# The third mixture of experts as an unrolled pipeline with paired experts and GpSimd additions

## The diff under test

The stage is written anew. The hardware loops become unrolled code of 17 turns, in which each engine works on group n and finishes group n-1. Experts go in pairs. The first layers of a pair use the two halves of the array's rows (the transposed tokens stand twice in `xt`), and their second layers the two halves of its columns, so that one [128 x 384] tile holds both outputs. The third layer of a pair is one [128 x 128] matrix for each sample, giving both experts' unweighted outputs side by side; VectorE multiplies them by the shares straight from PSUM, and GpSimd adds the two pairs and then the two halves. VectorE adds the shared network with all biases, and the state. The matmuls with `pick` are gone, the first layers' biases move to ScalarE's relu and the gate's to VectorE, normalising is done for four groups at once, and the four transposes of the shares become one. The diff without its declarations and without VectorE's routing and normalising (the same operations, in functions `normalise`, `scores`, `softmax`, `best`, `choose`, `shares`):

```diff
+        H1, H2, P, SH, misc, turn_bank = psum[0:2], psum[2], psum[3:5], psum[5], psum[6], psum[7]
...
+            def hidden(n, p):
+                pe.wait_ge(xt_ready, n + 1)
+                if n + p >= 1:
+                    pe.wait_ge(r1_ready, 5 * n + 3 * p)
+                for i in range(2):
+                    rows = slice(64 * i, 64 * i + 64)
+                    mm = pe.matmul(H1[i][:, 0:TG], w1[rows, 1 + p, :], xt[rows, n % 2, :], start=True, stop=True)
+                mm.then_inc(h1_done, 1)
...
+            def second(n, k):
+                if 3 * n + k >= 1:
+                    pe.wait_ge(r2_ready, 3 * n + k)
+                pe.wait_ge(r1_ready, 5 * n + (2, 3, 5)[k])
+                if k == SHARED:
+                    mm = pe.matmul(H2[:, 0:TG], w2s[:], r1[0:64, 4, :], start=True, stop=True)
+                else:
+                    for i in range(2):
+                        mm = pe.matmul(H2[64 * i:64 * i + 64, 0:TG], w2p[:, k + i, :], r1[:, k + i, :], start=True, stop=True,
+                                       skip_group_check=True)
+                mm.then_inc(h2_done, 1)
+
+            def out(n, k):
+                pe.wait_ge(r2_ready, 3 * n + k + 1)
...
+                for s in range(G):
+                    if k == SHARED:
+                        mm = pe.matmul(SH[0:T, E * s:E * s + E], r2[:, k, T * s:T * s + T], w3s[:], start=(s == 0), stop=False,
+                                       skip_group_check=True)
+                    else:
+                        mm = pe.matmul(P[k // 2][0:T, 128 * s:128 * s + 128], r2[:, k, T * s:T * s + T], w3p[:, k // 2, :],
+                                       start=True, stop=True)
+                mm.then_inc(out_done, 1)
...
+            for n in range(NG + 1):
+                now, last = live(n), live(n - 1)
+                if now:
+                    hidden(n, 0)
+                if last:
+                    second(n - 1, SECOND)
+                    out(n - 1, FIRST)
+                if now:
+                    hidden_shared(n)
+                if live(n + 1):
+                    turn(n + 1)
+                if now:
+                    second(n, FIRST)
+                if last:
+                    out(n - 1, SHARED)
+                    turn_shares(n - 1)
+                if now:
+                    hidden(n, 1)
+                if live(n + 1):
+                    logits(n + 1)
+                if last:
+                    out(n - 1, SECOND)
+                if now:
+                    second(n, SHARED)
+                if last:
+                    bias(n - 1)
...
+            for n in range(NG + 1):
+                now, last = live(n), live(n - 1)
+                if now:
+                    relu(n, 0)
+                    exponential(2 * n + 1)
+                if last:
+                    relu_second(n - 1, SECOND)
+                if now:
+                    relu_shared(n)
+                if live(n + 1):
+                    keep_turned(n + 1)
+                if now:
+                    relu_second(n, FIRST)
+                if last:
+                    keep_shares(n - 1)
+                if now:
+                    relu(n, 1)
+                    exponential(2 * n + 2)
+                    relu_second(n, SHARED)
+                if n % Q == 1 and n // Q + 1 < NG // Q:
+                    deviation(n // Q + 1)
+
+        @block.gpsimd
+        def _(pool):
+            for n in range(NG):
+                pool.wait_ge(prod_ready, 2 * n + 2)
+                pool.tensor_tensor(tmp[:, 0], tmp[:, 0], tmp[:, 1], ALU.add).then_inc(paired, 1)
+                pool.wait_ge(paired, n + 1)
+                if n >= 1:
+                    pool.wait_ge(h_ready, n)
+                pool.tensor_tensor(acc[:], tmp[:, 0, :, 0], tmp[:, 0, :, 1], ALU.add).then_inc(gated, 1)
...
+            def weigh(n, p):
+                dve.wait_ge(out_done, 3 * n + 2 * p + 1)
+                if p == 0:
+                    dve.wait_ge(comb_ready, n + 1)
+                if n >= 1:
+                    dve.wait_ge(gated, n)
+                dve.tensor_tensor(tmp[:, p], P[p][0:T].rearrange("t (s i e) -> t s i e", s=G, i=2),
+                                  comb[:, n % 2, :, 2 * p:2 * p + 2].unsqueeze(3).to_broadcast([T, G, 2, E]), ALU.mult).then_inc(prod_ready, 1)
+
+            def add(n):
+                h = group_of(H, n)
+                dve.wait_ge(gated, n + 1)
+                dve.wait_ge(shared_done, n + 1)
+                dve.tensor_tensor(acc[:], acc[:], SH[0:T, 0:G * E].rearrange("t (s e) -> t s e", s=G), ALU.add
+                                  ).then_inc(shared_read, 1)
+                dve.wait_ge(shared_read, n + 1)
+                dve.tensor_tensor(h, h, acc[:], ALU.add).then_inc(h_ready, 1)
+                dve.wait_ge(h_ready, n + 1)
...
+            for n in range(NG + 1):
+                now, last = live(n), live(n - 1)
+                if n % Q == 0 and n // Q + 1 < NG // Q:
+                    norm = normalise(n // Q + 1)
+                if last:
+                    weigh(n - 1, 0)
+                if now:
+                    softmax(n)
+                    best()
+                if last:
+                    weigh(n - 1, 1)
+                if now:
+                    choose()
+                for _ in range((2, 2, 1, 0)[n % Q]):
+                    next(norm, None)
+                if now:
+                    shares(n)
+                if live(n + 1):
+                    scores(n + 1)
+                if last:
+                    add(n - 1)
```

More of the change, by code:

```diff
@@ L1870, in build_mlp2 @@
 def build_mlp2(nc, d, H):
-    UNITS, X = 5, 4
+    X, Q = 4, 4
+    PAD, MARK = -1e30, -3e38
+    W = X + 8
     with Stage(nc) as ctx:
@@ new lines, in build_mlp2 @@
+        ident, gate, gate_b = sb("ident", [128, 128]), sb("gate", [E, X]), sb("gate_b", [T, X])
+        w1, b1 = sb("w1", [128, 3, 128]), sb("b1", [128, 5])
+        w2p, w2s, b2 = sb("w2p", [128, 4, 64]), sb("w2s", [64, 128]), sb("b2", [128, 3])
+        w3p, w3s, b3 = sb("w3p", [128, 2, 128]), sb("w3s", [128, E]), sb("b3", [G * (X + 1), G * E])
+        consts = [(ident, "ident"), (gate, "f2_gate"), (gate_b, "f2_gate_b"), (w1, "f2_w1"), (b1, "f2_b1"),
+                  (w2p, "f2_w2p"), (w2s, "f2_w2s"), (b2, "f2_b2"), (w3p, "f2_w3p"), (w3s, "f2_w3s"), (b3, "f2_b3")]
@@ new lines, in build_mlp2 @@
+        st, xc, sq = sb("st", [T, 4, Q * G]), sb("xc", [T, Q * G, E]), sb("sq", [T, Q * G, E])
+        xn, xt = sb("xn", [T, 2, Q * G, 2, E]), sb("xt", [128, 2, TG])
+        r1, r2 = sb("r1", [128, 5, TG]), sb("r2", [128, 3, TG])
+        tmp, acc = sb("tmp", [T, 2, G, 2, E]), sb("acc", [T, G, E])
+        val, mark = sb("val", [T, G, W]), sb("mark", [T, G, W])
+        top8, find = sb("top8", [T, G, 8]), sb("find", [T, G, 8])
+        ex, small, spare = sb("ex", [T, G, X]), sb("small", [T, 2, G]), sb("spare", [T, 2])
@@ new lines, in build_mlp2 @@
+        comb, combt = sb("comb", [T, 2, G, X + 1]), sb("combt", [G * (X + 1), 2, T])
+        consts_in, chain_dve = sem("consts_in"), sem("chain_dve")
+        var_ready, std_ready, xn_ready, turned, xt_ready = (
+            sem("var_ready"), sem("std_ready"), sem("xn_ready"), sem("turned"), sem("xt_ready"))
+        logits_done, logits_read, exp_in, exp_out = sem("logits_done"), sem("logits_read"), sem("exp_in"), sem("exp_out")
+        comb_ready, comb_turned, combt_ready = sem("comb_ready"), sem("comb_turned"), sem("combt_ready")
@@ L1895, in build_mlp2 @@
         h1_done, r1_ready, h2_done, r2_ready = sem("h1_done"), sem("r1_ready"), sem("h2_done"), sem("r2_ready")
-        c_done, hw_ready, y_part, y_done = sem("c_done"), sem("hw_ready"), sem("y_part"), sem("y_done")
+        out_done, prod_ready, shared_done, shared_read = (
+            sem("out_done"), sem("prod_ready"), sem("shared_done"), sem("shared_read"))
+        paired, gated, h_ready = sem("paired"), sem("gated"), sem("h_ready")
         block = ctx.block()
-        per_front = Norm.LINKS + 4 + 4 + 4
@@ L1899, in build_mlp2 @@
-        xt = sb("xt", [E + 1, TG])
-        pe_at, act_at, dve_at = (3, 4), (1, 3, 4, 5), (0, 0, 1, 3, 4, 4, 4)
-        first = 6
+        FIRST, SHARED, SECOND = range(3)
+        live = lambda n: 0 <= n < NG
         @block.sync
@@ L1910, in _ @@
         def _(pe):
-            pe.wait_ge(consts_in, 16 * len(consts))
[L1912 to L1958, removed]
+            def turn(m):
+                pe.wait_ge(xn_ready, m // Q + 1)
+                if m >= 1:
+                    pe.wait_ge(logits_read, m)
+                for s in range(G):
+                    mm = pe.transpose(misc[:, T * s:T * s + T],
+                                      xn[:, m // Q % 2, G * (m % Q) + s].rearrange("t i e -> t (i e)"), ident[0:T, 0:T])
+                mm.then_inc(turned, 1)
@@ new lines, in logits @@
+            def logits(m):
+                pe.wait_ge(xt_ready, m + 1)
+                for s in range(G):
```

(182 more changed lines are left out.)

## The program it belongs to

```python
# h = h + _L2_ffn_ref(_layernorm(h), ...)
E, TOPK = 4, 2                       # four routed experts, two chosen per token
def _shared_mlp(x, W1, b1, W2, b2, W3, b3):       # 64 -> 64 -> 128 -> 64
    h = relu(x @ W1 + b1)
    h = relu(h @ W2 + b2)
    return h @ W3 + b3
def _experts_mlp(x, eW1, eb1, eW2, eb2, eW3, eb3):  # each expert 64 -> 128 -> 64 -> 64
    h = relu(einsum('baf,efh->ebah', x, eW1) + eb1[:, None, None, :])
    h = relu(einsum('ebah,ehg->ebag', h, eW2) + eb2[:, None, None, :])
    return einsum('ebag,ego->ebao', h, eW3) + eb3[:, None, None, :]
# gate: softmax(x @ gW + gb), top 2 of 4, softmax over the two gates, all others 0
# out = shared_mlp(x) + sum over experts of share * expert output
```

## Where the time went without the edit

| | us |
|---|---|
| median of 3 executions | 10159.71 (10135.25 to 10166.75) |
| profiled execution, its time | 10141.19 |
| profiled execution, span of the trace | 10139.4 |
| TensorE matmul busy over the span | 9356.4 (92%) |
| VectorE, ScalarE, GpSimd busy over the span | 5123.8, 4450.6, 1283.0 |
| first and last addition of a group to H in this stage (start) | 5206.6, 5695.5 |

### Profiler output for the unedited kernel

The page is one execution under the profiler, slowest core; times in us unless marked ns, Lnnn a source line. Parts: engine busy times, 40 slices in busy tenths (PEclk is TensorE's granted clock), DMA queues, the critical chain, the costliest instruction groups (busy, mean ns, idle before and its releaser), DMA issues. The chain is left out here.

```text
span 10139.4 us, 170416 instructions
## 1 busy us (share of the span) xinstructions
PE 9356.4 (92%) x62970; PEld 5509.0 (54%) x62970; DVE 5123.8 (51%) x13083; ACT 4450.6 (44%) x8833; POOL 1283.0 (13%) x1700
## 2 busy tenths in 40 slices
PE   6988999999999898667889876999999999999998
PEld 4554555555444464334655564566666666666665
DVE  1232222222333465444322596777777777777764
ACT  2222222222223475434533463555555555555554
POOL 1111111111000124111000021111111111111110
PEclk7788999998999999578965687999999999999998
DMA  6667897797856204011000002434434444434442
GB/s 169 171 190 202 215 246 210 206 257 192 205 146 166 72 2 97 13 36 28 2 4 0 3 7 80 116 105 112 110 105 111 109 107 112 109 105 111 109 112 66
DMA packets 782942, 1144.90 MB, mean 113 GB/s; under 512 B 132452, under 2 KB 557700, under 8 KB 758314
## 3 DMA queue, kind: packets, MB, share of 16 engines
q1 hardware_dynamic: 731082, 956.13, 38.0%
q0 software_dynamic: 51072, 178.29, 4.8%
HBM read 783.54 MB, written 199.49 MB: 97 GB/s over the span
## 5 line engine op out<-in xcount | busy, mean ns | idle before, releaser
L2618 PE MATMUL pk_kv<-pk_wt,pk_table 128*128 128x384 f32 x8192 | 2978.6, 485 | 0.0
L3011 DVE SCALAR_TENSOR_TENSOR pk_wt<-pk_sc,pk_ex 128x768 f32<-128x768 f32 x2048 | 1954.8, 955 | 1092.4 <-ACT pk_ex L2784 1078.3
L2784 ACT ACTIVATE pk_ex<-pk_sc,pk_shift 128x768 f32<-128x768 f32 x2048 | 1835.1, 900 | 1098.6 <-PE pk_sc L2606 1098.6
L2618 PEld LDWEIGHTS pk_kv<-pk_wt,pk_table 128*128 128x128 f32 x8192 | 1493.1, 189 | 686.1
L657 ACT ACTIVATE ft_vtmp<-ft_pa,ft_conv_b 128x512 f32<-128x512 f32 x512 | 352.2, 688 | 1936.7 <-PE ft_pa L545 1936.7
L538 PE MATMUL ft_pa<-ft_img,ft_conv_w 96*32 96x504 f32 (+1 forms) x9216 | 1121.0, 622 | 1.8 <-DMA ft_img<-ft_acts_scratch 1.8
L2606 PE MATMUL pk_sc<-pk_stack,pk_sel 96*128 96x384 bf16 x4096 | 1008.0, 327 | 2.0 <-DVE pk_wt L3011 1.3
L769 DVE SCALAR_TENSOR_TENSOR ft_anew<-ft_vtmp 128x512 f32<-128x512 f32 x512 | 354.4, 692 | 864.8 <-ACT ft_vtmp L657 836.8
L2606 PEld LDWEIGHTS pk_sc<-pk_stack,pk_sel 96*128 96x128 bf16 x4096 | 376.3, 99 | 577.5 <-issue 313.3
L538 PEld LDWEIGHTS ft_pa<-ft_img,ft_conv_w 96*32 96x32 f32 x9216 | 269.2, 113 | 618.9 <-issue 546.4
L545 PE MATMUL ft_pa<-ft_inv_w,ft_zt 128*128 128x256 f32 x2048 | 600.6, 418 | 0.0
(11 more groups left out here) (474 smaller groups left out, 12937.2 us busy)
## 6 DMA issues: line engine op xcount, KB each, us to landing
ft_img<-ft_acts_scratch SPq DMA_DIRECT2D x1152, 256.0 KB
pk_table<-in_pk_table_dram SPq DMA_DIRECT2D x128, 2048.0 KB, 8.5
pk_stack<-pk_piece SPq DMA_DIRECT2D x3072, 48.0 KB, 2.2
ft_acts_scratch<-ft_anew POOLq DMA_DIRECT2D x192, 512.0 KB, 7.2
ft_img<-in_x_dram SPq DMA_DIRECT2D x128, 432.0 KB
ft_lines_scratch<-ft_y POOLq DMA_DIRECT2D x200, 256.0 KB, 6.3
ft_y<-ft_lines_scratch SPq DMA_DIRECT2D x400, 128.0 KB, 6.5
f_share<-f_share_scratch SPq DMA_DIRECT2D x32, 768.0 KB, 7.9
```

The costliest lines, as they stand in the source:

```text
L2618: mm = pe.matmul(KV[u][:, 0:TG], table[:, u, 2 * c + k, :], wt[:, g % 3, k, :], start=(c == 0 and k == 0), stop=(c == STEPS - 1 and k == 1))
L2784: act.activation(ex[:, g % 2], SC[g % 2][:, :, 0:TG], ACT.Exp, bias=shift[:]).then_inc(ex_ready, 1)
L3011: dve.scalar_tensor_tensor(wt[:, g % 3], SC[g % 2][:, :, 0:TG], 0.0, ex[:, g % 2], ALU.is_ge, ALU.mult).then_inc(wt_ready, 1)
```

## Timing with the edit

Run time went down by 3.1%.

| | before | after |
|---|---|---|
| median, us | 10147.48 (10129.76 to 10166.75, 4 executions) | 9851.23 (9815.61 to 9866.22, 4 executions) |
| ratio after to before | | 0.9693, 95% interval 0.9672 to 0.9714 |
| profiled execution, span, us | 10139.4 | 9852.1 |
| first to last addition of a group to H (15 turns), us | 488.9 | 193.9 |
| a turn of the stage, us | 32.6 | 12.93 |

The kernel became 3.1% faster, 296 us by the medians. Between the first and the last addition to H the stage is 295.0 us shorter. The spans differ by 287.3: in the profile after, the stage begins 22 us later, in code that did not change, and its first addition comes 11.7 us later.

The account below looks back on a forecast made before the run. TensorE was taken to bound the stage before, 32.6 us a group at clock 0.50, about 522 for sixteen. Seventeen turns of 14.5 us take 247, saving 275: 9885 us, range 9820 to 9995.

Parts of the forecast that it names:

- TensorE's work, forecast at 17.5 us a turn at half clock: In the rewritten stage, TensorE needs 23.6 us a group if nothing else changes, some 17.5 if paired products overlap.
- Transposes, gate and biases, forecast at 3 us: TensorE's small work per group in the stage, about 4.6 us before, falls to an estimated 3.
- this overlap is worth some 6 us a turn: Paired products in different halves of TensorE's array may overlap, taking its work from 23.6 to some 17.5 us a turn.
- the clock would be near 0.92 and a turn then 14.5 us: At a neighbouring stage's clock of 0.92 TensorE's work is 9 to 12 us; with waits, a turn is 14.5 us.
- their forecasts of 6 and 8: Per turn of the stage, ScalarE has seven relus of 0.58 us and small work, about 6 us; VectorE about 8.
- GpSimd's additions are off the path: GpSimd's two additions per turn of the stage take about 1.5 us and do not set the period.
- the order of issue would chain the engines one behind the other: Single-buffered banks chain TensorE's 23.6, ScalarE's 6 and VectorE's 8 us: 38 us a turn, 10280 in all; slower, chance 0.02.

## Review

### Why the prediction was right in its time and wrong in some of its steps

The forecast was 9885 us, within 9820 to 9995, faster with a chance of 0.95. Measured were 9851.23, so the direction and the range held. That the time came so near is in part luck: the clock was forecast too high and the waits too long, and the two errors work against each other.

**Main cause.** TensorE set the period of this stage before, busy 488.88 of 488.90 us at a granted clock of 0.50 (1.2 GHz). The change cuts the time per group of four samples from 32.6 to 12.93 us, and the stage (here always the fifteen turns from the first addition to the state to the last) from 488.9 to 193.9, by 295. First, TensorE has less to stream: a whole turn of the new stage at half clock takes 17.75 us in place of 32.6, which would be 266 us for fifteen turns, 223 of the 295 (an estimate from that turn). Second, its clock rises, to 0.78 on average, which gives the other 72, net of the waits that come with it. The two do not add up freely: in the old stage, the clock alone was worth 185 us (with its five-row products padded to 128 rows, as many as before, it had a clock of 0.86 and took 304.0 us, in one execution). Together they meet the waits between the engines: a turn of the new stage at full clock takes 12.06 us, of which TensorE is busy for 9.76.

**TensorE's work, forecast at 17.5 us a turn at half clock: right.** Measured are 17.75. The broadcasts of the shares (five products with 5 rows, that is of contraction length 5, 8.2 us a group) are gone, the output products fall from 7.5 us a group to 5.2, and the eight paired products cost as much as four: at half clock a pair in two halves of the array takes 1.48 us and a single product 1.47. Transposes, gate and biases, forecast at 3 us, take 3.5.

**That this overlap is worth some 6 us a turn (23.6 to 17.5 at half clock): not in the result.** With the pairs moved out of their halves, each product on its own, the kernel took 9856.61 us in place of 9851.23 and the stage 197.1 in place of 193.9: the granted clock was 0.92 in place of 0.78 and paid for the longer products.

**That the clock would be near 0.92 and a turn then 14.5 us: wrong in both.** The clock was 0.78 in the mean, changing from turn to turn between its two levels. The forecast for a turn at the high clock left 2.5 to 5.5 us for waits beside TensorE's 9 to 12; at full clock a turn took 12.06 us, 9.76 of work and 2.3 of waits. So turns of about 12 us at full clock and 17.75 at half make the 12.93 in the mean. ScalarE's 5.2 us a turn (with eight relus, where the forecast counted seven) and VectorE's 7.3 were near their forecasts of 6 and 8.

**That GpSimd's additions are off the path: wrong.** Their length was forecast at 1.5 us a turn and is 1.98 (1.26 and 0.72), but what counts is whom they hold up. While they run, VectorE's copy of 96x4 elements takes 870 ns and a subtraction of 96x16 takes 678; with the additions moved to VectorE they take 159 and 171. The Trainium skill, page "SBUF — State Buffer", section "Who interferes with whom", says that VectorE and GpSimd share a pair of SBUF ports under an exclusive lock, and that copies and instructions with two SBUF inputs can need it; the trace agrees, as both instructions end 0.03 us after GpSimd's. The two VectorE instructions stand between the last weighted product and the exponential, behind which ScalarE's relu and TensorE's next product wait. In one turn of the new stage's trace TensorE waits 1.43 us there and goes on at full clock; in the next it waits 1.44 us and goes on at half. With the additions on VectorE, TensorE's waits before the second layers of the pairs fell from 17.3 to 8.9 us over fifteen turns, the clock was 0.90 in place of 0.78, the stage took 161.2 us in place of 193.9, and the kernel 9813.34 us: this part of the change works against the rest by about 33 us, most of it by way of the clock (TensorE busy for 148.95 us in place of 173.11 with the same products).

**That the order of issue would chain the engines one behind the other (10280 us)** did not come about: in a turn at half clock TensorE was busy for 17.75 of 17.75 us.

What stays open is which part of the change lifts the new stage's clock. The old stage with one broadcast in place of five had a clock of 0.57, with five broadcasts of 128 rows 0.86, and the new one with five 5-row products added 0.70. The products that share the array are not what lifts it, as without the sharing the clock was 0.92. The other differences, such as the 64 rows of the first layers in place of 65, the wider output products or TensorE's waits, were not tried one by one, and neither were the unrolling and the moved biases.

### What to carry to other kernels

Where TensorE is busy throughout and the granted clock is still 0.50, look for products that use few rows of the array (a short contraction) and try padding them with zeros before rebuilding anything: one padded constant was worth 130 to 145 us of this kernel, in the one execution taken. When work moves from VectorE to GpSimd, compare the lengths of VectorE's small instructions that run beside it, and see whether a chain passes through them; here the engine that was to be relieved had the same busy time either way, 109 us. At a clock that changes, a saving in products can be taken back by the clock, as with the products that shared the array here (clock 0.78 with the sharing, 0.92 without, and 194 against 197 us), so read both in the same window.

### What the hardware showed that was not expected

- A float32 product of 384 columns cost the kernel less with 128 rows than with 5. Five more per turn of the new stage with 128 rows: clock 1.00, no time lost; with 5 rows: clock 0.70, 77 us lost. In the old stage, padding five products per group from 5 rows to 128 raised the clock from 0.50 to 0.86.
- TensorE was busy without a gap for 488.9 us at half clock. The Trainium skill, page "TensorE: Matmul & The Clock Gate", section "What's actually happening", says that the clock is set by how busy the engine has recently been, and shows full clock for the busy state. The trace differs if busy is read as the profile's busy time: 488.88 of 488.90 us, clock 0.50.
